# One activation for two gates, one wait at the hidden state and a later spike threshold in a fused LSTM and spiking recurrence

### Which function is being tuned?

```python
def step(carry, xw_t):                 # LSTM, xW = x @ Wx + b
    prev_h, prev_c = carry
    a = xw_t + prev_h @ Wh
    i = jax.nn.sigmoid(a[:, :Hdim])
    f = jax.nn.sigmoid(a[:, Hdim:2 * Hdim])
    o = jax.nn.sigmoid(a[:, 2 * Hdim:3 * Hdim])
    g = jnp.tanh(a[:, 3 * Hdim:])
    next_c = f * prev_c + i * g
    next_h = o * jnp.tanh(next_c)
    return ((next_h, next_c), next_h)
...
def step(carry, wx_t):                 # spiking layer, Vz is V without its diagonal
    ut, st = carry
    ut = a * (ut - st) + (1.0 - a) * (wx_t + st @ Vz)
    st = spike_boxcar(ut - THRESHOLD)
    return ((ut, st), st)
...
x = x + _L0_cond_ref(x, cond_1024, ...)
x = x + _L1_cond_ref(x, ...)
```

### Which lines change?

- The i turn and the g sums now lie in two neighbouring PSUM banks, and one activation of 128 x 8 elements takes the tanh of both; the g weights and biases are doubled so that one scale fits.
- The scan's two inputs lie in one tile; the turn of f goes to PSUM (in the bank of the spike product) and no longer to SBUF; TensorE's spike product waits for the tanh of f as well.
- The tanh of o and the tanh of the cell state count one semaphore, and VectorE waits for it once at h. The waits of the turns of g and o stand ahead of the scan's inputs and not after the scan.
- The spike layer's threshold moves from before the turn of f to behind the turn of i.
- h of a chunk's last step is written once, not twice.
- At the start: the small arrays come in one load, biases of the first chunk are added by VectorE and not by products, the loads come in another order, and 25 warm-up products stand where 14 did.

```diff
 def pe_rec(pe, s, vv, zeros=0, lstm=True):
     pe.wait_ge(s_ready, vv + 1 + EARLY)
+    if lstm:
+        pe.wait_ge(forget_parts, 2 * (vv + LAG + 1))
...
 def dve_lstm(dve, s, t0, spiking, ending):
     dve.wait_ge(f_summed, t + 1)
-    nc.vector.transpose(ft[:, :], f_ps[:, 0:HB]).then_inc(ft_ready, 1)
+    nc.vector.transpose(ft_ps, f_ps[:, 0:HB]).then_inc(ft_ready, 1)
     dve.wait_ge(i_summed, t + 1)
-    nc.vector.transpose(it_ps, i_ps[:, 0:HB]).then_inc(it_ready, 1)
+    nc.vector.transpose(it_ps, i_ps[:, 0:HB]).then_inc(ig_parts, 1)
...
+    if spiking and (s > 1 or ending):
+        dve_threshold(dve, (s - 2) % STEPS, t - 1 - LAG)
+    if spiking and s == 1:
+        dve.wait_ge(wy_summed, t0)
+    if s == 2:
+        dve.wait_ge(g_multiplied, t0 + STEPS)
+        dve.wait_ge(g_set, t0)
+    if s == 3:
+        dve.wait_ge(o_multiplied, t0 + STEPS)
+        dve.wait_ge(o_set, t0)
     dve.wait_ge(forget_parts, 2 * (t + 1))
     nc.vector.scalar_tensor_tensor(out=scan_add[:, :, 2], in0=tf[:, :], scalar=1.0, in1=c_half[:, :],
                                    op0=ALU.add, op1=ALU.mult).then_inc(scan_parts, 1)
-    dve.wait_ge(scan_parts, 3 * (t + 1))
+    dve.wait_ge(scan_parts, 2 * (t + 1))
...
     if s == 2:
-        dve.wait_ge(g_multiplied, t0 + STEPS)
-        dve.wait_ge(g_set, t0)
         turn(g_next[:, :, :], gi_ps).then_inc(g_turned, STEPS)
     if s == 3:
-        dve.wait_ge(o_multiplied, t0 + STEPS)
-        dve.wait_ge(o_set, t0)
         turn(o_next[:, :, :], yfo_ps).then_inc(o_turned, STEPS)
-    dve.wait_ge(o_ready, t + 1)
-    dve.wait_ge(tanh_ready, t + 1)
-    nc.vector.scalar_tensor_tensor(out=h_of((s + 1) % STEPS), in0=gate_o, scalar=1.0,
-                                   in1=by_half(c_tanh), op0=ALU.add, op1=ALU.mult).then_inc(h_ready, 1)
-    if s == STEPS - 1:
-        nc.vector.scalar_tensor_tensor(out=h_of(STEPS), in0=gate_o, scalar=1.0,
-                                       in1=by_half(c_tanh), op0=ALU.add,
-                                       op1=ALU.mult).then_inc(h_kept, STEPS)
+    dve.wait_ge(h_parts, 2 * (t + 1))
+    nc.vector.scalar_tensor_tensor(out=h_of(s + 1), in0=gate_o, scalar=1.0, in1=by_half(c_tanh),
+                                   op0=ALU.add, op1=ALU.mult).then_inc(h_ready, 1)
...
 def act_chunk(act, t0):
-    nc.scalar.activation(by_half(tf[:, :]), batch_rows(ft[:, :]),
+    nc.scalar.activation(by_half(tf[:, :]), batch_rows(ft_ps),
                          ACT.Tanh, scale=0.25).then_inc(forget_parts, 1)
-    act.wait_ge(it_ready, t + 1)
-    nc.scalar.activation(by_half(scan_add[:, :, 1]), batch_rows(it_ps),
-                         ACT.Tanh, scale=0.25).then_inc(scan_parts, 1)
-    act.wait_ge(g_summed, t + 1)
-    nc.scalar.activation(by_half(scan_mul[:, :, 2]), g_ps[:, :, lo:hi],
-                         ACT.Tanh, scale=0.5).then_inc(scan_parts, 1)
+    act.wait_ge(ig_parts, 2 * (t + 1))
+    nc.scalar.activation(ig_tanh, ig_ps[:, :, :, lo:hi], ACT.Tanh, scale=0.25).then_inc(scan_parts, 1)
     act.wait_ge(o_summed, t + 1)
-    nc.scalar.activation(by_half(to[:, :]), o_ps[:, :, lo:hi], ACT.Tanh, scale=0.25).then_inc(o_ready, 1)
+    nc.scalar.activation(by_half(to[:, :]), o_ps[:, :, lo:hi], ACT.Tanh, scale=0.25).then_inc(h_parts, 1)
     act.wait_ge(c_ready, t + 1)
-    nc.scalar.activation(c_tanh, scan[:, :, 2], ACT.Tanh, scale=0.5).then_inc(tanh_ready, 1)
+    nc.scalar.activation(c_tanh, scan[:, :, 2], ACT.Tanh, scale=0.5).then_inc(h_parts, 1)
...
 def dve_chunk(dve, lstm, spiking, ending, t0, preparing=False):
     for s in range(STEPS):
         if lstm:
-            dve_lstm(dve, s, t0, spiking)
+            dve_lstm(dve, s, t0, spiking, ending)
...
         if spiking and (s > 0 or ending):
-            dve_spike(dve, (s - 1) % STEPS, t - LAG)
+            dve_potential(dve, t - LAG)
...
 def pool_chunk(pool, ending, more, t0, stored=None):
-    pool.wait_ge(h_kept, t0)
+    pool.wait_ge(h_ready, t0 + 1)
```

More of the change, by code:

```diff
@@ L28 @@
 EARLY = 1
-WARM_UPS, WARM_SEEDS, WARM_COLS = 14, 4, 512
+WARM_UPS, WARM_SEEDS, WARM_COLS = 25, 4, 512
 DVE_CHUNKS, DVE_FIRST, ACT_CHUNKS = 12, 4, 8
@@ L42, with build @@
 WIDE = PAD + BATCH + PAD
-def build(nc, x, cond, wx, wh, bias, bias_lines, bias_units, wt, v, eye, noteye, alpha_row, alpha_unit, out):
+BIAS_FI, BIAS_GO, COND, ALPHA = 0, 2 * HB, 2 * HB + 2 * HALVES, 2 * HB + 2 * HALVES + KB
+SMALL = ALPHA + HALVES
+def build(nc, x, small, wx, wh, wt, v, eye, noteye, alpha_row, out):
     with ExitStack() as ctx:
@@ L66, in build @@
         noteye_sb = sb("noteye_sb", [128, HALVES, HID])
-        bias_row = sb("bias_row", [1, ZW])
+        small_sb = sb("small_sb", [128, SMALL])
         bias_fi = sb("bias_fi", [128, 2, HB])
         bias_go = sb("bias_go", [128, 2, HALVES])
-        ones = sb("ones", [1, ROWS])
+        raw_fi = small_sb[:, BIAS_FI:BIAS_GO].rearrange("p (n c) -> p n c", n=2)
+        raw_go = small_sb[:, BIAS_GO:COND].rearrange("p (n k) -> p n k", n=2)
+        cond_sb, a_raw = small_sb[:, COND:ALPHA], small_sb[:, ALPHA:SMALL]
         idle_bf = sb("idle_bf", [128, WARM_COLS], BF16)
@@ L87, in build @@
         to = sb("to", [128, KB])
-        scan_mul = sb("scan_mul", [128, KB, 3])
-        scan_add = sb("scan_add", [128, KB, 3])
+        scan_in = sb("scan_in", [128, 2, HALVES + 1, BATCH, 3])
+        scan_line = scan_in[:, :, :, :, :].rearrange("p n k b s -> p (n k b s)")
+        add_line, mul_line = (scan_line[:, lo:lo + 3 * KB] for lo in (1, 3 * (KB + BATCH)))
+        scan_add, scan_mul = (a.rearrange("p (m s) -> p m s", s=3) for a in (add_line, mul_line))
+        ig_tanh = scan_in[:, :, 0:HALVES, :, 2]
         f_next = sb("f_next", [128, HB])
@@ L107, in build @@
         out_unit = sb("out_unit", [128, HALVES, ROWS])
-        f_ps, i_ps, o_bank, g_bank = bank("f_ps"), bank("i_ps"), bank("o_ps"), bank("g_ps")
-        unit_ps = bank("unit_ps")
+        f_ps, i_ps, o_bank = bank("f_ps"), bank("i_ps"), bank("o_ps")
+        pair_ps = ctx.enter_context(nc.psum_tensor("pair_ps", [128, 2, 512], F32))
+        unit_ps, g_bank = pair_ps[:, 0], pair_ps[:, 1]
         it_ps, c_tanh = unit_ps[:, 0:HB], unit_ps[:, 2 * HB:2 * HB + KB]
+        ig_ps = pair_ps[:, :, 0:HB].rearrange("p n (k r) -> p n k r", r=C)
         scan_flat = unit_ps[:, HB:HB + 3 * KB]
         scan = scan_flat.rearrange("p (m s) -> p m s", s=3)
-        g_ps, o_ps = (b[:, 0:HALVES * ROWS].rearrange("p (k r) -> p k r", r=ROWS) for b in (g_bank, o_bank))
+        g_ps, o_ps = (b[:, 0:HALVES * C].rearrange("p (k r) -> p k r", r=C)[:, :, 0:ROWS] for b in (g_bank, o_bank))
         rec_ps = bank("rec_ps")
+        ft_ps = rec_ps[:, HB:2 * HB]
         gi_ps, yfo_ps = bank("gi_ps"), bank("yfo_ps")
@@ L121, in h_left, with last_h @@
             return h_pad[:, slot, k, PAD - at:PAD - at + ROWS]
+        def last_h(s):
+            return s if s else STEPS
         def h_of(slot):
@@ L135, in build @@
         wh_in = sem("wh_in")
-        cond_in = sem("cond_in")
-        bias_in = sem("bias_in")
-        weights_in = sem("weights_in")
+        small_in = sem("small_in")
+        alpha_in = sem("alpha_in")
+        eye_in = sem("eye_in")
+        v_in = sem("v_in")
+        wt_in = sem("wt_in")
         idle_ready = sem("idle_ready")
-        ones_ready = sem("ones_ready")
         bias_doubled = sem("bias_doubled")
         table_ready = sem("table_ready")
+        g_doubled = sem("g_doubled")
         setup = sem("setup")
@@ L151, in build @@
         first_seeded = sem("first_seeded")
+        first_set = sem("first_set")
         g_multiplied = sem("g_multiplied")
@@ L202, in product, with product_unit @@
             return last
-        def product_unit(ps, right, w, gate, cols):
+        def product_unit(ps, right, w, gate, cols, start=False):
             for m in range(HALVES):
@@ L209, in product_unit @@
                         last = nc.tensor.matmul(ps[C * j:C * (j + 1), m, cols], w[:, k, lo:lo + C], right(k),
-                                                start=False, stop=k == HALVES - 1, skip_group_check=True)
+                                                start=start and m == 0 and k == 0, stop=k == HALVES - 1,
+                                                skip_group_check=True)
             return last
@@ L215, in pe_first_seeds @@
             pe.wait_ge(x_doubled, STEPS)
[L216 to L229, removed]
+            product(f_ps, ROWS, lambda k: x_seed[:, k, :], wx_sb, True, F).then_inc(first_seeded, 1)
+            product(i_ps, ROWS, lambda k: x_seed[:, k, :], wx_sb, True, I).then_inc(first_seeded, 1)
+            product_unit(o_ps, lambda k: x_seed[:, k, :], wx_sb, O, slice(0, ROWS), True).then_inc(first_seeded, 1)
+            pe.wait_ge(g_doubled, 1)
+            product_unit(g_ps, lambda k: x_seed[:, k, :], wx_sb, G, slice(0, ROWS), True).then_inc(first_seeded, 1)
         def pe_x(ps, gate, halves=range(HALVES)):
@@ L280, in pe_lstm, with gate_set, turn_wy, dve_potential @@
```

(124 more changed lines are left out.)

32 lines of the change are left out of this document (8 added, 24 removed).

### What did one profiled run look like?

One profiled execution on the slowest core, in us unless ns is written; L12 is line 12 of the kernel. 1 busy time (PEld: TensorE's weight loads), 2 busy tenths in 40 slices (PEclk: granted clock), 3 DMA queues, 4 the chain that ended last, 5 costly groups with the idle time before them and its releaser, 6 DMA issues. The chain is left out here.

```text
span 2105.0 us, 311959 instructions
## 1 busy us (share of the span) xinstructions
PE 1880.0 (89%) x135610; PEld 1640.4 (78%) x135610; DVE 1668.1 (79%) x10258; ACT 1037.0 (49%) x6659; POOL 958.2 (46%) x4368
## 2 busy tenths in 40 slices
PE   6998898989898998989898989989898989899987
PEld 5777777777777777777777777778777777777776
DVE  2888788888888888888888888888888878788887
ACT  2555454545454544545454545454454545454554
POOL 2444444444444444444444444444444444444444
PEclk7999999999999999999999999999999999999999
DMA  2000000000000000000000000000000000000000
GB/s 67 3 3 2 3 2 3 2 3 2 3 3 3 3 3 3 3 3 3 3 2 3 2 3 2 3 3 3 2 3 3 3 3 3 3 2 3 2 3 3
DMA packets 75597, 8.80 MB, mean 4 GB/s; under 512 B 74433, under 2 KB 74689, under 8 KB 75202
## 3 DMA queue, kind: packets, MB, share of 16 engines
q1 hardware_dynamic: 74880, 7.51, 2.6%
q10 hardware_dynamic: 578, 0.08, 0.0%
HBM read 5.46 MB, written 2.10 MB: 4 GB/s over the span
## 5 line engine op out<-in xcount | busy, mean ns | idle before, releaser
L199 PE MATMUL f_ps<-wh_sb,h_pad 128*8 128x64 f32 x16384 | 421.8, 220 | 147.3 <-DVE h_pad L350 133.8
L403 ACT ACTIVATE tf<-ft 128x4 f32<-128x4 f32 x1024 | 210.7, 206 | 608.5 <-DVE ft L321 608.5
L209 PE MATMUL o_ps<-h_pad,wh_sb 128*32 128x2 f32 x32768 | 484.3, 174 | 7.4 <-issue 7.4
L199 PE MATMUL rec_ps<-v_sb,spikes 128*2 128x64 f32 x16400 | 463.2, 219 | 5.2 <-DVE spikes L314 4.0
L209 PE MATMUL g_ps<-h_pad,wh_sb 128*32 128x2 f32 x32768 | 466.3, 172 | 1.0 <-issue 1.0
L199 PEld LDWEIGHTS f_ps<-wh_sb,h_pad 128*8 128x8 f32 x16384 | 245.0, 89 | 262.0 <-DVE h_pad L350 241.0
L209 PEld LDWEIGHTS g_ps<-h_pad,wh_sb 128*32 128x32 f32 x32768 | 432.0, 111 | 1.0 <-issue 1.0
L199 PE MATMUL i_ps<-wh_sb,h_pad 128*8 128x64 f32 x16384 | 418.9, 220 | 0.0
L209 PEld LDWEIGHTS o_ps<-h_pad,wh_sb 128*32 128x32 f32 x32768 | 398.4, 108 | 7.8 <-issue 7.8
L431 POOL TENSOR_TENSOR decay<-u,a_unit 128x4 f32<-128x4 f32 x1024 | 204.1, 199 | 206.2 <-DVE u L311 206.1
L350 DVE SCALAR_TENSOR_TENSOR h_pad<-to,unit_ps 128x4 f32<-128x4 f32 x1024 | 162.2, 158 | 159.6 <-ACT unit_ps L415 120.0
(11 more groups left out here) (83 smaller groups left out, 2730.7 us busy)
## 6 DMA issues: line engine op xcount, KB each, us to landing
x_load<-x SPq DMA_DIRECT2D x257, 8.0 KB, 1.6
out<-out_unit SPq DMA_DIRECT2D x256, 8.0 KB, 1.4
wx_sb<-wx SPq DMA_DIRECT2D x1, 1024.0 KB, 5.4
wh_sb<-wh SPq DMA_DIRECT2D x1, 1024.0 KB, 7.8
v_sb<-v SPq DMA_DIRECT2D x1, 256.0 KB, 4.1
noteye_sb<-noteye SPq DMA_DIRECT2D x1, 256.0 KB, 4.3
eye_sb<-eye SPq DMA_DIRECT2D x1, 256.0 KB, 4.5
wt_sb<-wt SPq DMA_DIRECT2D x1, 256.0 KB, 5.7
```

The costliest lines, as they stand in the source:

```text
L199: last = nc.tensor.matmul(ps[C * j:C * j + rows, 0:HB], left(k), w[:, k, lo:lo + HB], start=start and k == 0, stop=k == HALVES - 1, skip_g ...
L209: last = nc.tensor.matmul(ps[C * j:C * (j + 1), m, cols], w[:, k, lo:lo + C], right(k), start=False, stop=k == HALVES - 1, skip_group_chec ...
L403: nc.scalar.activation(by_half(tf[:, :]), batch_rows(ft[:, :]), ACT.Tanh, scale=0.25).then_inc(forget_parts, 1)
```

### What were the times without the change?

| what | value |
|---|---|
| median time | 2105.0 us |
| the profiled execution's own time | 2107.55 us |
| its span | 2105.0 us |
| mean granted TensorE clock | 0.991 |
| busy: PE, PEld, DVE | 1880.0, 1640.4, 1668.1 us |
| busy: ACT, POOL | 1037.0, 958.2 us |
| granted clock from 60 to 2080 us | 1.00 |
| granted clock from 27 to 60 us | 0.64 |
| first product of x starts (bias line into f) | 11.05 us |
| ScalarE's doubling of the bias line, which releases it | 9.81 us, takes 1.05 us |
| starts of the f product in four successive steps near 1000 us | 1001.41, 1003.38, 1005.39, 1007.36 us |

### What was predicted before the run?

The prediction took the chain repeated 1024 times, not one engine, as the bound: 0.12 us x 1024 = 123 us off, plus 4 us at the start, so 2105 - 123 - 4 = 1978 us, range 1945 to 2040.

### Faster or slower?

New time over old: 0.9416, so faster.

The changed kernel takes 1981.99 us (median of 4 runs, 1981.03 to 1983.23), the kernel before 2105.09 us beside it (4 runs, 2104.1 to 2105.99): a ratio of 0.9416, 95% interval 0.9399 to 0.9432. That is 123.1 us less, or 0.120 us for each of the 1024 steps, the start included. Span and clock of the profiled execution are 1981.0 us and 0.993.

The account below looks back on a forecast made before the run.

Parts of the forecast that it names:

- The bound: Whole kernel: the chain of products, turns, tanh, scan, tanh, h and next f product, repeated 1024 times, sets the time.
- The scan 0.06 us earlier: Ahead of the scan: one activation for i and g ends near 1002.59, so the scan can start 0.06 us earlier.
- the threshold's new place: Ahead of the turn of f: moving the threshold away, with that turn read from PSUM, should bring the forget product forward.
- the missing 0.01 us: At the scan's other input: the forget product alone would allow 0.05 us of the 0.06 us gain.
- h 0.07 us earlier: At h, after the tanh of the cell state: dropping the second wait saves 0.07 us a step.
- TensorE's hold on some steps: Second step of a chunk: the turn releasing TensorE's next product moves by 0.06 us, not 0.13, losing some gain at h.
- 4 x 0.13 = 0.52: Each step: the gains at the scan and at h together, 0.13 us, counted as 0.12 after the second step's loss.
- The start: Kernel start: first products no longer wait for the bias line ending at 10.86 us; perhaps 4 us.
- The way to the other side: Threshold unoverlapped before the forget product: scan 0.06 us later, nothing gained at h, 2166 us; slower by over 0.2%: 0.06.

### Why was the prediction right?

The kernel ran 123 us shorter (1982 us, and 1978 were forecast) because the chain that repeats in each step lost two delays that ended it: ScalarE's second small activation ahead of the scan, and VectorE's semaphore instruction ahead of h.

- The bound. The forecast said that a chain of products, turns, tanh, scan and h sets the time, and no engine's busy share. The median chunk of four steps went from 7.950 to 7.488 us; 0.462 x 256 = 118 us of the 123 are there, spread over the run.
- The scan 0.06 us earlier. From the turn of i to the scan it was 571 ns before and is 512 ns after. With the one activation for i and g taken apart into two, and all else as changed, it was 573 ns again and the kernel took 2026.5 us, 44.5 more than the changed one. The forecast had also asked help of the threshold's new place; that step was not needed: with the threshold put back alone the scan kept 514 ns, and the kernel took 1976.2 us, 5.8 less than the changed one. The turn of f in PSUM was not tried alone; with the threshold put back the forget product still starts 1.012 us behind f in the second and third step of a chunk, and 1.032 to 1.037 before, so PSUM may be what gave the missing 0.01 us.
- h 0.07 us earlier. From the end of the tanh of the cell state to h it was 102 ns and is 32 ns. With the wait taken apart again it was 102 ns and the kernel took 2029.2 us, 47.2 more. The forecast put this down to a second wait as such, and that was not exact. With two waits in the other order it was 33 ns and the kernel took 1973.5 us. What costs 66 ns is that the wait for the late signal stands in an instruction of its own ahead of h. In the kernel before, swapping those two lines alone gave 2057.7 us where it took 2108.0.
- The sum. Taken out one at a time, the two parts lengthen the median chunk by 0.228 and 0.210 us, together 0.438 of the 0.462. In whole times they give 44.5 + 47.2 = 92 of the 123 us. Of the other 31 us, 14 are long intervals that fall at fixed places of VectorE's loop, of which each of the two kernels had fewer (13.4 and 16.8 us in all, where the changed kernel has 22.0); 6 are the rest of the chunk, 4 the start, and 7 are not accounted for. The rest of the chunk can lie in its first step: there the turn of f starts 0.470 us behind the f product and started 0.576 behind it before. The threshold is not the cause, since with it put back alone it is 0.472; the second write of h, which the change took out just ahead of this turn, is the likely one, but no run tried it alone.
- TensorE's hold on some steps. The forecast took part of the gain at h off for the second step of a chunk, where TensorE's next product waits for a turn. That loss did not come: before, in the changed kernel, and in the kernel before with the waits at h swapped, the f product starts 0.056 us behind the end of the second step's h. It was the third step that TensorE held: in the kernel before with the waits at h swapped, h ended 0.16 us ahead of the f product that it releases (median). Half of what the third step gained (from 2.01 to 1.89 us between its f product and the next, medians from 700 to 1100 us) rests on a part of the diff that the forecast didn't price: the waits of the turns of g and o moved ahead of the scan's inputs. With them put back alone that step took 1.95 us and the kernel 1990.8, 8.8 more than the changed one. The moved waits have a price as well: with them and the threshold both ahead of the forget product, the scan of the third step starts 558 ns behind the turn of i, and 512 in the other steps; with either of the two put back alone it is 511 to 514 in all four.
- Luck in the total. The chunk fell 0.06 us short of 4 x 0.13 = 0.52, and the forecast had allowed 0.04, but for a hold in the second step that wasn't there. The largest single shortfall is the third step's scan, 0.046 us, so that the sum came out this close is in part luck.
- The start. Forecast 4 us. The 32nd h came at 97.0 us before and at 89.3 after, 7.7 less; 31 steps of 0.116 us are 3.6 of it (the mean step from there to the end went from 2.014 to 1.897), and 4.1 are the start's. The forecast named the first products' wait for the bias line, and TensorE's first product does start earlier, at 8.69 us and not 11.05. But the granted clock from 27 to 60 us was also higher, 0.74 and not 0.64 (a mix of its two levels in both kernels), and the shares of the two were not taken apart.
- The way to the other side, the threshold standing in the way between the turn of i and the forget product, did not come about: it starts at 1003.41 us in a step in which the tanh of f ends at 1003.48, so VectorE had nothing else to do.

The Trainium skill, Perfetto Trace Analysis, section Identifying Dependency Chains, says that an instruction that waits on several engines may have semaphore instructions inserted ahead of it. Here such an instruction stands ahead of h although both signals come from one engine, ScalarE, and h starts 66 ns behind it; the page gives no price and doesn't say which wait goes there.

### What carries over to other kernels?

Where a short operation follows the last of several signals, let the late one sit on the operation itself (in these kernels that is the wait written first) and clear the others in earlier instructions, or count them in one semaphore: here that was 0.07 us at h in each of 1024 steps, and in the kernel before two swapped lines were worth 50 us. Two small activations whose inputs are ready together cost their second start, 0.07 us, so join them where scale and layout allow. When a chain gets shorter, look at once for the engine that now holds the next step, as TensorE did behind the turn of g, and move what feeds it; then see what the move delays, as the scan of the third step here.

### What was not expected of the hardware?

- Intervals of h that exceed their median by 0.1 to 0.7 us come at fixed places of VectorE's unrolled loop of 48 steps, two to four in each round, the longest at the loop's end (0.50 us beyond the median in the changed kernel, 0.68 before). They add up to 13 to 25 us, and kernels that differ in a few instructions have them at other places and in other amounts. So kernels with the same median chunk can lie some 8 us apart, as the changed kernel and the one with two waits in the other order did (7.488 and 7.491 us a chunk, 1982.0 and 1973.5 us). The longest of them holds VectorE's branch back to the loop's start: from the end of the branch's record to VectorE's next one it is 0.45 us (median of 21 rounds, before and after). What causes the others was not tried. The Trainium skill, Runtime: NRT & Kernel Launch, section Instruction fetch mechanics, tells of instructions fetched in blocks and of a stall where a branch leaves the window; no run here shows that this is the cause.
- The tanh of f takes 206 ns from SBUF before and 173 ns from PSUM after, with the same 128 x 4 elements. The Trainium skill, VectorE: DVE Perf Modes, section The TRN2 errata — SBUF-src ops pay a fixed extra latency per instruction, gives ScalarE fewer cycles from PSUM than from SBUF (172 and 224 beside the elements); the trace agrees in direction, with 33 ns.
